# The state of a squared linear attention, kept by groups of four heads on column and row tiles

**Profile.** How to read it: one execution, slowest core, us unless ns; L and a number is a source line. 1 busy time by engine, 2 the same in 40 slices (tenths; PEclk the granted TensorE clock), 3 DMA queues, 4 the chain that set the end, 5 groups by cost and what they waited for, 6 DMA issues and landing times.

```text
span 917.3 us, 22134 instructions
## 1 busy us (share of the span) xinstructions
PE 793.7 (87%) x8130; PEld 499.2 (54%) x8130; DVE 707.5 (77%) x1817; ACT 433.9 (47%) x929; POOL 502.2 (55%) x666
## 2 busy tenths in 40 slices
PE   3787888794989898989989998989898989889895
PEld 1655665572555565545555555555555545555553
DVE  1488888876597877788888888787877788888785
ACT  3388888833344343434443434444443444443441
POOL 4146667555356564647464655556564546473642
PEclk9799999995899997999999999999997999999998
DMA  9212223212001010101101010101010101000000
GB/s 271 70 50 80 70 74 93 75 51 69 1 14 36 13 37 13 36 13 36 28 21 48 9 40 13 35 13 36 13 37 12 36 13 36 22 26 25 2 14 12
DMA packets 42203, 36.49 MB, mean 40 GB/s; under 512 B 1744, under 2 KB 34544, under 8 KB 42096
## 3 DMA queue, kind: packets, MB, share of 16 engines
q1 hardware_dynamic: 40320, 29.37, 11.4%
q10 hardware_dynamic: 1776, 5.70, 2.0%
HBM read 22.48 MB, written 12.58 MB: 38 GB/s over the span
## 4 chain that ended last, share of the span: by engine, by line
PE 59%; POOL 13%; issue 9%; DVE 9%; ACT 8%; DMA 0%; POOLq 0%; DVEq 0%; ACTq 0%
PE bank L1236 11%; PE bank L1139 10%; POOL t L1468 6%; PE bank L1113 6%; PE bank L1184 5%; PE bank L1164 4%; PE bank L1178 4%; POOL pat L1444 3%; PE bank L1151 2%; DVE acc L1663 2%; DVE ms L1547 2%; PE bank L1194 2%; PE bank L1244 2%; ACT kTm L708 2%; DVE pT L869 2%
## 5 line engine op out<-in xcount | busy, mean ns | idle before, releaser
L1444 POOL TENSOR_SCALAR_AFFINE_SELECT pat<-pat 128x512 f32<-128x512 f32 x256 | 219.7, 884 | 233.6 <-ACT pat L1358 228.1
L1358 ACT ACTIVATE pat<-bank 128x512 f32<-128x512 f32 x256 | 138.9, 593 | 176.0 <-PE bank L1139 173.5
L1663 DVE SCALAR_TENSOR_TENSOR acc<-bank,w,acc 128x128 f32<-128x128 f32 x448 | 156.9, 350 | 27.8 <-PE bank L1236 14.1
L1236 PE MATMUL bank<-mexp,y1T 128*128 128x512 f32 x256 | 158.4, 704 | 8.3 <-DVE acc L1663 8.3
L1139 PE MATMUL bank<-qm,b_kT 32*32 32x512 f32 (+3 forms) x2048 | 145.4, 447 | 13.7 <-ACT pat L1358 12.0
L1236 PEld LDWEIGHTS bank<-mexp,y1T 128*128 128x128 f32 x256 | 43.3, 206 | 73.9 <-issue 42.7
L1376 ACT ACTIVATE zT<-bank 128x128 f32<-128x128 f32 x64 | 17.8, 278 | 131.4 <-PE bank L1184 131.4
L1178 PEld LDWEIGHTS bank<-fqT,state 128*128 128x128 f32 x480 | 64.4, 199 | 28.0 <-issue 27.9
L1184 PE MATMUL bank<-pat,vm 128*32 128x128 f32 x2048 | 70.0, 278 | 0.0
L1164 PEld LDWEIGHTS bank<-qkv,fk 128*128 128x128 f32 x480 | 61.6, 200 | 7.7 <-issue 7.7
L1164 PE MATMUL bank<-qkv,fk 128*128 128x128 f32 x480 | 64.3, 283 | 0.0
(11 more groups left out here) (147 smaller groups left out, 1513.5 us busy)
## 6 DMA issues: line engine op xcount, KB each, us to landing
xs<-x_dram SPq DMA_DIRECT2D x16, 256.0 KB
xn_scratch<-xn SPq DMA_DIRECT2D x16, 256.0 KB
y_scratch<-y SPq DMA_DIRECT2D x16, 256.0 KB
b_xs<-x_dram SPq DMA_DIRECT2D x16, 256.0 KB, 3.3
b_xn<-xn_scratch SPq DMA_DIRECT2D x16, 256.0 KB, 3.6
b_y<-y_scratch SPq DMA_DIRECT2D x16, 256.0 KB, 2.8
out_dram<-outs SPq DMA_DIRECT2D x16, 256.0 KB, 2.5
w1T<-w1T_dram ACTq DMA_DIRECT2D x4, 512.0 KB, 11.7
```

The costliest lines, as they stand in the source:

```text
L1236: nc.tensor.matmul(to[:], y1T[b.parity][:, c * P:(c + 1) * P], mexp[:, half * 512:(half + 1) * 512], start=True, stop=True)\
L1358: nc.scalar.activation(pat[c % 2][:, g * GA:(g + 1) * GA, :].rearrange("p j q -> p (j q)"), S_BANKS[k][:], ACT.Square, scale=1.0 / DA).the ...
L1444: nc.gpsimd.affine_select(out=heads, in_=heads, compare_op=ALU.is_ge, fill=zero, base=0, pattern=[[0, GA], [1, P]], channel_multiplier=-1) ...
L1663: nc.vector.scalar_tensor_tensor(out=acc[e % 2][:, c, :], in0=src[:, k * D:(k + 1) * D], scalar=w[b.parity][:, c, e:e + 1], in1=prior, op0 ...
```

**Timings so far.**

- median of 3 runs: 922.21 us (921.58 to 922.53)
- profiled execution: its own time: 919.14 us
- profiled execution: span of the trace: 917.3 us
- PE matmuls, busy: 793.7 us (87%), 8130 instructions
- PE weight loads, busy: 499.2 us (54%), 8130 instructions
- DVE busy: 707.5 us (77%), 1817 instructions
- POOL busy: 502.2 us (55%)
- ACT busy: 433.9 us (47%)
- mean granted TensorE clock: 0.931 of full speed
- chain that ended last, by engine: PE 59%, POOL 13%, issue 9%, DVE 9%, ACT 8%

**Task.**

```python
xn = _layernorm(x, axis=-1)                       # x: 16 sequences, 512 positions, 128 features, float32
x = x + attn(xn) + ffn(xn)

def attn(x):                                      # 16 heads of 8 features
    q, k, v = split(x @ Wq.T + bq), split(x @ Wk.T + bk), split(x @ Wv.T + bv)
    q = _apply_rope(_rmsnorm(q, norm_w), cos, sin)
    k = _apply_rope(_rmsnorm(k, norm_w), cos, sin)
    scores = jnp.einsum('bqhd,bkhd->bhqk', q, k)
    pattern = jnp.square(scores / D_HEAD) * causal
    z = jnp.einsum('bhqk,bkhd->bqhd', pattern, v).reshape(B, S, D_MODEL)
    return x + z @ Wo.T

def ffn(x):                                       # softmax attention of 4 heads, then 8 experts, one for each row
    y1 = _ln(x + _mha(x, ...), ln1_g, ln1_b)
    return _ln(y1 + _moe(y1, ...), ln2_g, ln2_b)
```

**Modification.** The 16 heads are taken in four groups of four: 160 products against 32 columns of v. Of a group's 160 products, the first 128 fill a block of rows, and the last 32 stand in a strip of 32 rows; the strips of the four groups share a fifth block. The state becomes 128 x 160 in one PSUM bank in place of 128 x 640 in two, `dve_state` is one operation with a new small table `headw`, built once from `featw`, and its semaphore counts one instead of two. `pe_state`, `pe_fq` and the state part of `pe_values` write column tiles of 32 (the strips read row tiles of 32 as well), and the strip of `fq` is turned by a matmul with the identity instead of a transpose. Two buffers also change places in the order in which SBUF is given out.

```diff
@@ squared_attention_and_experts
-    state = [sb(f"state{i}", [P, FB, D]) for i in two]
+    state = [sb(f"state{i}", [P, OFF, 32]) for i in two]
...
-    S_BANKS, G_BANKS, ST_A, ST_B, B_Z = bank[0:2], bank[2:5], bank[5], bank[6], bank[7]
+    S_BANKS, G_BANKS, B_ST, B_Z = bank[0:2], bank[2:5], bank[5], bank[7]
...
@@ pe_fq (FG = GA * OFF * DA = 160)
+        src = fq[(c + 1) % 2][:].rearrange("p h o i -> p (h o i)").rearrange("p (g f) -> p g f", g=GA)
         for k in range(FB):
...
-            last = nc.tensor.transpose(to[:, k % 4 * P:(k % 4 + 1) * P], fq[(c + 1) % 2][:].rearrange("p h o i -> p (h o i)")[:, k * P:(k + 1) * P], ident[:])
+            if k < GA:
+                last = nc.tensor.transpose(to[:, k * P:(k + 1) * P], src[:, k, 0:P], ident[:])
+            else:
+                for g in range(GA):
+                    last = nc.tensor.matmul(to[32 * g:32 * g + 32, 0:P], src[:, g, P:FG], ident[:], start=True, stop=True)
@@ pe_state
-            pe.wait_ge(s["state"].sem, s["state"].by(b, 2 * c))
-        for k in range(FB):
-            to = ST_A[:, k * P:(k + 1) * P] if k < 4 else ST_B[:, 0:P]
-            last = nc.tensor.matmul(to, fk[c % 2][:].rearrange("p h o i -> p (h o i)")[:, k * P:(k + 1) * P],
-                                    qkv[b.parity][:, c, 2 * D:3 * D], start=(c == 0 and k in (0, 4)), stop=(c == TT - 2),
+            pe.wait_ge(s["state"].sem, s["state"].by(b, c))
+        src = fk[c % 2][:].rearrange("p h o i -> p (h o i)")
+        for g in range(GA):
+            nc.tensor.matmul(B_ST[:, 32 * g:32 * g + 32], src[:, FG * g:FG * g + P], qkv[b.parity][:, c, 2 * D + 32 * g:2 * D + 32 * g + 32],
+                             start=(c == 0 and g == 0), stop=(c == TT - 2), skip_group_check=True)
+        for g in range(GA):
+            last = nc.tensor.matmul(B_ST[32 * g:32 * g + 32, P:FG], src[:, FG * g + P:FG * (g + 1)],
+                                    qkv[b.parity][:, c, 2 * D + 32 * g:2 * D + 32 * g + 32], start=False, stop=(c == TT - 2),
                                     skip_group_check=True)
@@ pe_values
-            pe.wait_ge(s["state"].sem, s["state"].by(b, 2 * c))
-            for k in range(FB):
-                nc.tensor.matmul(B_Z[:, 0:P], state[(c - 1) % 2][:, k, :], fqT[(c + 1) % 2][:, k, :], start=(k == 0), stop=False,
+            pe.wait_ge(s["state"].sem, s["state"].by(b, c))
+            by_head, turned = state[(c - 1) % 2], fqT[(c + 1) % 2]
+            for g in range(GA):
+                nc.tensor.matmul(B_Z[32 * g:32 * g + 32, 0:P], by_head[:, g, :], turned[:, g, :], start=True, stop=False,
                                  skip_group_check=True)
+            for g in range(GA):
+                r = slice(32 * g, 32 * g + 32)
+                nc.tensor.matmul(B_Z[r, 0:P], by_head[r, GA, :], turned[r, GA, :], start=False, stop=False, skip_group_check=True)
@@ dve_state
-        nc.vector.tensor_tensor(state[c % 2][:, 0:4, :], ST_A[:].rearrange("p (k d) -> p k d", k=4), featw[:, 0:4, :], ALU.mult)\
+        nc.vector.tensor_tensor(state[c % 2][:], B_ST[:, 0:FG].rearrange("p (k d) -> p k d", k=OFF), headw[:], ALU.mult)\
             .then_inc(s["state"].sem, 1)
-        nc.vector.tensor_tensor(state[c % 2][:, 4, :], ST_B[:, 0:P], featw[:, 4, :], ALU.mult).then_inc(s["state"].sem, 1)
@@ dve_tables
+        featw, headw = m["featw"], m["headw"]
+        nc.vector.tensor_copy(headw[:, 0:GA, :], featw[:, 0, 0:32].unsqueeze(1).broadcast_to([P, GA, 32])).then_inc(rope_ready, 1)
+        for g in range(GA):
+            r = slice(32 * g, 32 * g + 32)
+            nc.vector.tensor_copy(headw[r, GA, :], featw[r, g + 1, r]).then_inc(rope_ready, 1)
```

More of the change, by code:

```diff
@@ L24 @@
 FB = HA * OFF * DA // P
+FG = GA * OFF * DA
 E, FF = 8, 512
@@ L139, in build @@
         featw = loaded["featw"]
+        headw = sb("headw", [P, OFF, 32])
         jmask = loaded["jmask"]
@@ L508, in tables_in @@
     def tables_in(eng):
-        eng.wait_ge(rope_ready, 3 * TT)
+        eng.wait_ge(rope_ready, 3 * TT + 1 + GA)
         eng.wait_ge(m_read, E)
@@ L947, in squared_attention_and_experts @@
 def squared_attention_and_experts(nc, t, bank, m):
-    ident, wqkvT, woT, mexp, cpad, wg, bqkv, ln, rope, featw, jmask = (
-        m[k] for k in ("ident", "wqkvT", "woT", "mexp", "cpad", "wg", "bqkv", "ln", "rope", "featw", "jmask"))
+    ident, wqkvT, woT, mexp, cpad, wg, bqkv, ln, rope, headw, jmask = (
+        m[k] for k in ("ident", "wqkvT", "woT", "mexp", "cpad", "wg", "bqkv", "ln", "rope", "headw", "jmask"))
     upper, ones, first, mhalf, lneps, eps, carry = (m[k] for k in ("upper", "ones", "first", "mhalf", "lneps", "eps", "carry"))
@@ L976, in squared_attention_and_experts @@
     outs = [sb(f"outs{i}", [P, TT, D]) for i in two]
+    second_qd = sb("qd1", [P, TT, H2, DA + OFF - 1])
     sq = sb("sq", [P, TT, H2, DA])
@@ L984, in squared_attention_and_experts @@
     qm = [sb(f"qm{i}", [P, GA, TT * P]) for i in two]
-    qd = [sb(f"qd{i}", [P, TT, H2, DA + OFF - 1]) for i in two]
+    qd = [sb("qd0", [P, TT, H2, DA + OFF - 1]), second_qd]
     vm = [sb(f"vm{i}", [P, TT, HA, 32]) for i in two]
@@ L1024, in squared_attention_and_experts @@
         va=1, ra=1, rb=1, rc=1, rr=1, qn=1, t1=TT, t2=2, qr=1, qd=2, qT=1, qm=GA, kT=1,
-        fk=TT - 1, fq=TT - 1, fqT=2 * (TT - 1), st_full=TT - 1, state=2 * (TT - 1),
+        fk=TT - 1, fq=TT - 1, fqT=2 * (TT - 1), st_full=TT - 1, state=TT - 1,
         s_full=HA, pat=HA, masked=HA, z_full=TT, z=TT, y1T=1, lg=1, top=1, sh=1, ge=1, gs=1, gr=1,
```

**Predicted.** It took TensorE to bound most of a batch, a serial relay through ACT, DVE and POOL the rest. About -0.9 us per batch on the chain, times 16 about -14 us, gave 908 us, between 899 and 919.

**Effect.** Run time went up by 3.5%.

The changed kernel takes 955.31 us (955.19 to 956.39) against 922.37 us before (now of four runs each): 1.0351 times, interval 1.0329 to 1.0374. It is slower by 33 us, not faster by 14. All ratios and intervals compare runs in the fast state, which leaves out a run over 1.5% above its kernel's fastest (only two, of the kernel with wide adds further down).

A forecast was written before the change was run, and what follows sets the result against it.

The forecast's parts named there:

- the sum on the chain: Three pieces, each twice per batch on the chain of waits: 2 x (-0.61 + 0.02 + 0.14) = -0.9 us, times 16 about -14 us.
- turning the query features: One transpose of five (0.55 us) becomes eight column-tile instructions, 0.25 us: plus 0.14 us per occurrence.
- adding to the state: Ten instructions in 1.12 us become eight with 128-column weights, 0.89, plus eight small at 0.03: 1.14 us, plus 0.02.
- applying it: Applying the state: ten instructions, 1.11 us, become sixteen on column tiles, about 0.50 us: minus 0.61 per occurrence.
- way to the other side: Longer 1.75 us idle beside the relay; low-clock stretches growing by over 1 us per batch give about 926 us; slower 0.10.
- The price of column tiles: 0.032 us per column-tile instruction, from the values' 32 instructions in 1.01 us; applying the state thus about 0.50 us.
- the weights, not the streamed columns, set the pace: State adds: eight matmuls keep 128-column weights and lose only moving columns, so they still take 0.89 us.
- VectorE's relief: VectorE drops from 0.68 us plus a 128-column operation to one of 160 columns, over 0.4 us less; mostly off chain, uncounted.

**Why the prediction was wrong.**

**The main cause is TensorE's clock, not its work.** The span grew from 917.3 to 954.7 us while the mean granted clock fell from 0.931 to 0.893. Span times clock is 854 us before and 853 after, and within 853 to 856 in five variants that were run; only one with 17 us of work added outside any wait stands higher, at 867. So all of the 37 us that the profiled execution lost is time at the 1.2 GHz level. It lies behind the first two groups of scores of a batch, between which TensorE waits 0.80 us for ACT: there the clock falls a second time, in 11 of the last 15 batches after the change against two before, and mostly stays low for 10.24 us instead of 3.41. These second falls add up to 106 us against 7; the first ones, earlier in the batch behind the wait for the rotated queries, shrank from 55 us to 31. That is 75 us more at half the clock, and half of it is the 37 us. With one useless matmul put into the 0.80 us wait, the changed kernel had no second fall and took 912.06 us, 43 us less than without, though a batch without any low stretch stayed as long (41.36 us for 41.37). The same matmul at a place where TensorE doesn't wait left seven second falls, and the kernel took 961.6 us. The wait alone is not the cause: the kernel before has it too, 0.80 us in every batch, mostly without a fall.

**The step that failed first: taking the sum on the chain for the change in time.** The forecast priced the three pieces (turning the query features, adding to the state, applying it) at the full clock, came to -14 us, and left the low stretches as they were; that these grow stood only in its way to the other side, with slower at 0.10. The batches without any low stretch show what the work itself gave: 41.37 us against 41.60, 0.23 us or some 4 us in 16 batches. The clock took back ten times that.

**The price of column tiles was mis-sized.** The forecast took 0.032 us for an instruction on a column tile from the matmuls that multiply the scores by v, 32 of them in 1.01 us. A run of eight, one float32 matmul for each of the four tiles, took 0.35 to 0.36 us, 0.045 each. Applying the state fell from 1.11 to 0.70 us, not to 0.50; turning the features rose from 0.55 to 0.80, not 0.69; adding rose from 1.12 to 1.21, not 1.14, and there the eight small instructions cost 0.20 us, less than priced, and the eight with 128 columns of weights 1.01, where 0.89 was forecast. The net is -0.07 us per occurrence, twice that per batch on the chain, where -0.45 was forecast; what else makes the 0.23 us per batch was not traced. The Trainium skill, "TensorE: Matmul & The Clock Gate" (Part 3, measured speedup against the span model), gives a pack of tiles the time of one matmul and about 4 ns for each further tile; by that an estimate for these eight is 0.23 us, one matmul's two instructions at 0.11 us each (the kernel before applied the state with ten in 1.11 us) and three times 4 ns. The trace has 0.35 to 0.36, and the measurement decides. The Trainium skill's "TensorEngine Tiling (Array Packing)" (Key Properties) says that a change of tiling mode drains the engine; no run here took such a change apart from the rest.

**That the weights, not the streamed columns, set the pace of the narrow adds was right.** With the kernel before otherwise unchanged, ten instructions that stream 32 columns took 1.04 us, those with 128 columns 1.12; in the changed kernel the eight that stream 32 columns against only 32 columns of weights took 0.20 us, 0.025 each. The Trainium skill, "TensorE: Matmul & The Clock Gate" (LDWEIGHTS), gives a load 1/1.2 ns per column of the weights, an estimate of 0.107 us for 128. The trace of the ten agrees, 0.104 us per instruction; the eight of the changed kernel took more, 0.126 each, and why was not measured.

**Narrow adds lengthen a low stretch.** In the kernel before, a second fall lasted 3.41 us; with only the streamed columns cut to 32 it lasted 6.83 us in all ten cases, and the kernel took 936.53 us, 1.9% more than the 918.90 us of the kernel before beside it. In the changed kernel, adds of 128 columns again brought the usual length from 10.24 back to 3.41 us. Why the clock rises later behind narrow adds was not measured.

**But the adds are not the whole cause.** With adds of 128 columns again the changed kernel still took 945.86 us in its two fastest runs of four, 1.0294 times the kernel before where the change took 1.0351: the second falls stayed frequent (nine of 15), and the first low stretch was 6.83 us long in five of 15 batches (two before). And the old kernel with nothing but 0.22 us of work more per batch took 938.81 us against 920.86 beside it, 18 us more for 3.5 us of work, also by the clock (0.914). A matmul in the 0.80 us wait of the old kernel cost 11 us (931.52 against 920.86), though its batches without a low stretch stayed at 41.61 us. So small changes in what TensorE does near a fall change the pattern of the falls; that the kernel before happened to lie well with its batch against them fits this, but is not shown. How much of the 33 us belongs to the narrow adds, to the turned strips, to applying the state on tiles and to the shifted batch stays open; turning and applying were not tried by themselves.

**The strongest way to the other side named the right means at the wrong place.** It expected the idle time ahead of the rotated queries to grow and the low clock behind it to last. That idle time went from 1.75 to 1.80 us, and the low stretch behind it stayed at 3.41 us and became rarer (nine of 15 batches for 14). The loss came some 10 us later, behind the 0.80 us wait, which is as long as before the change.

**VectorE's relief was real and shows in no gain, as the forecast had counted it.** The operations that mask the state fell from 0.68 and 0.28 us to one of 0.32, VectorE's busy time by 27 us, and the one then waited for TensorE.

**What to carry to other kernels.**

Where the granted clock moves within a batch, sum a change twice: once by durations at the full clock, and once as span times mean clock; if only the second explains the result, look for the stretch at half clock and for what TensorE did just ahead of it. A gain of a few tenths of a microsecond per batch is smaller than what a changed pattern of falls can cost (0.22 us of work more per batch cost 18 us here), so try filling the wait ahead of a fall with a matmul: it took the changed kernel from 955 to 912 us, but made the kernel before slower, from 921 to 932 us, so it has to be measured each time. And price instructions on column tiles by a run as short as the one that you plan, not by a long one.

**What the runs showed of the hardware that was not expected.**

- Behind a wait of 0.80 us the clock can fall and stay at 1.2 GHz for 10.24 us while TensorE is busy without a pause (10.30 us busy of 10.30). With the same wait in every batch, the kernel before shows a fall there in two of 15.
- A batch longer by 0.22 us changed the mean granted clock from 0.931 to 0.914.
- Filling the 0.80 us wait behind the first scores with a matmul ended the second falls in both kernels, but in the kernel before the low stretch behind the wait for the rotated queries went from 3.41 to 6.83 us in most batches (12 of 15).
